# A rebuilt prologue: weight turns dealt out between the first batch's steps

## What was changed

One table, PROLOGUE, replaces the two halves of `first_half` and the block of weight turns between them. Every engine follows it: `a_weights g` is turn g with its copies, dealt between the a_ steps of batch 0. ScalarE waits for the memset of vx_a at its value copies only, and for that of vx_w at batch 0's b_values. In batch 0 the FP4 network uses the banks of `quad` instead of A0 and A1: tiles 0 and 2 use Q0 and Q1, tiles 1 and 3 use Q2 and Q3, and a tile waits for the product of the tile two before it. The first half of the hidden tiles is quantized in part before the last tile's product. Batch 1's a_turn, a_proj and a_scores 0 and 1 stand in the prologue, and the main part leaves them out. Six `a_fill` steps are products of the identity on TensorE whose results nobody reads (the function `fill`, unchanged, four matmuls of 512 columns in bf16).

```diff
         A_STEPS = [step[1:] for step in sorted(ORDER, key=lambda step: -step[0]) if step[1][0] == "a"]
 
+
+        PROLOGUE = [
+            (0, "a_turn"), (0, "a_proj", 0), (0, "a_proj", 1), (0, "a_weights", 2), (0, "a_weights", 3),
+            (0, "a_scores", 0), (0, "a_scores", 1), (0, "a_weights", 4), (0, "a_scores", 2), (0, "a_scores", 3),
+            (0, "a_weights", 5), (0, "a_weights", 6), (0, "a_state", 0), (0, "a_weights", 7), (0, "a_state", 1),
+            (0, "a_weights", 8), (0, "a_values", 0), (0, "a_values", 1), (0, "a_weights", 9), (0, "a_weights", 10),
+            (0, "a_y", 0), (0, "a_y", 1), (0, "a_weights", 11), (0, "a_y", 2), (0, "a_weights", 12), (0, "a_y", 3),
+            (0, "a_weights", 13), (0, "a_weights", 14), (0, "a_norm"), (0, "a_weights", 15), (0, "a_weights", 16), (0, "a_weights", 17),
+            (0, "a_normed"), (0, "a_fill", 1), (1, "a_turn"), (0, "a_quant"), (1, "a_proj", 0), (0, "a_fill", 0), 
+            (0, "a_turnq"), (0, "a_gate", 0), (0, "a_up", 0), (0, "a_gate", 1), (0, "a_up", 1), (0, "a_gate", 2),
+            (0, "a_up", 2), (0, "a_quanth", 0, 0), (0, "a_gate", 3), (1, "a_proj", 1), (0, "a_up", 3),
+            (0, "a_quanth", 0, 1), (0, "a_fill", 2), (0, "a_fill", 3), (0, "a_turnh", 0), (0, "a_quanth", 1, 0), (0, "a_quanth", 1, 1), (0, "a_fill", 4), (0, "a_fill", 5), (0, "a_turnh", 1),
+            (0, "a_down"), (0, "a_norm2"), (1, "a_scores", 0), (1, "a_scores", 1), (0, "a_normed2"),
+        ]
+        IN_PROLOGUE = {(name, *which) for j, name, *which in PROLOGUE if j == 1}
+
+        def prologue(steps):
+            for j, name, *which in PROLOGUE:
+                if name in steps:
+                    prologue_step(steps, j, name, which)
+
+        def prologue_step(steps, j, name, which):
+            steps[name](j, *which)
+
+        def ffn_bank(j, k):
+
+            return bank[k if j > 0 else {A0: Q0, A1: Q1}[k]]
+
+        def gate_banks(j, t):
+
+            return (ffn_bank(j, GATE_BANK), ffn_bank(j, UP_BANK)) if j > 0 or t % 2 == 0 else (bank[Q2], bank[Q3])
+
         def body(steps, i):
             for shift, name, *which in ORDER:
                 idx = i + shift
-                if name in steps and not (isinstance(idx, int) and (idx >= B or idx < (name[0] == "a"))):
+                early = idx == 1 and (name, *which) in IN_PROLOGUE
+                if name in steps and not early and not (idx >= B or idx < (name[0] == "a")):
                     steps[name](idx, *which)
 
         def all_bodies(steps):
             for i in range(B + 1):
                 body(steps, i)
-
-        def first_half(steps, j, late):
-
-            at = A_STEPS.index(("a_quant",)) + 1
-            for name, *which in A_STEPS[at:] if late else A_STEPS[:at]:
-                if name in steps:
-                    steps[name](j, *which)
 
         def since(eng, s, count):
 
...
+            def a_weights(j, g):
+                if g == HH_TURNED - 1:
+                    pool.wait_ge(w_turned, HH_TURNED)
+                    nc.gpsimd.memset(vx_w[:, :, :], 0.0).then_inc(vx_zero, 1)
+
+            STEPS = {"a_weights": a_weights, "a_norm": lambda j: rstd(j, 0), "b_norm": lambda i, half: rstd(i, 2, half), "a_norm2": lambda j: rstd(j, 1),
                      "d_norm": lambda i: rstd(i, 3), "d_normed": d_normed, "c_hidden": c_hidden}
             pool.wait_ge(zeroed, 2)
             pool.wait_ge(wq_step, 10)
             nc.gpsimd.memset(vx_a[:, :, :], 0.0).then_inc(vx_zero, 1)
-            first_half(STEPS, 0, late=False)
-            pool.wait_ge(w_turned, HH_TURNED)
-            nc.gpsimd.memset(vx_w[:, :, :], 0.0).then_inc(vx_zero, 1)
-            first_half(STEPS, 0, late=True)
...
                 act.wait_ge(p["qTa"], j + 1)
+                if j == 1:
+                    act.wait_ge(v["qx"], 10 * j)
                 for r in range(R):
                     act.activation(qx_a[:, :, r, :], by_chunk(bank[Q_BANK]), ACT.Copy,
...
                 act.wait_ge(p["vxa"], 2 * j + 2)
+                if j == 0:
+                    act.wait_ge(vx_zero, 1)
                 for m in range(M):
                     act.activation(own_head(vx_a, m), of_head(bank[VA_BANK], m), ACT.Copy).then_inc(a["vxa"], 1)
...
                 act.wait_ge(p["xqT"], j + 1)
-                act.activation(xqT[:, :], bank[TURNQ_BANK][:, :], ACT.Copy).then_inc(a["xqT"], 1)
+                act.activation(xqT[:, :], ffn_bank(j, TURNQ_BANK)[:, :], ACT.Copy).then_inc(a["xqT"], 1)
 
...
 
-            STEPS = {"a_turn": a_turn, "a_proj": a_proj, "a_values": a_values, "a_y": a_y, "a_turnq": a_turnq, "a_gate": a_gate, "a_turnh": a_turnh,
+            def a_weights(j, g):
+                turn_copies(g, g + 1)
+
+            STEPS = {"a_weights": a_weights, "a_turn": a_turn, "a_proj": a_proj, "a_values": a_values, "a_y": a_y, "a_turnq": a_turnq, "a_gate": a_gate, "a_turnh": a_turnh,
                      "b_turn": b_turn, "b_values": b_values, "b_turnqk": b_turnqk, "b_split": b_split, "b_turnm": b_turnm,
                      "b_score": b_score, "c_turn": c_turn, "c_gate": c_gate, "c_hidden": c_hidden, "d_hidden": c_hidden}
-            act.wait_ge(vx_zero, 1)
-            first_half(STEPS, 0, late=False)
-            turn_copies(EARLY_TURNS, len(turns))
-            act.wait_ge(vx_zero, 2)
-            first_half(STEPS, 0, late=True)
+            prologue(STEPS)
             all_bodies(STEPS)
...
                 pe.wait_ge(d_x, 16 * (j + 1))
+                if j == 1:
+                    pe.wait_ge(l_step[0], 1)
                 turn(bank[TURNA_BANK], lambda t: x_in[:, t, :], p["xTa"])
 
             def a_proj(j, part):
                 if part == 0:
                     pe.wait_ge(a["xTa"], j + 1)
-                    since(pe, l_step[1], 4 * j - 3)
+                    if j > 1:
+                        pe.wait_ge(l_step[1], 4 * j - 3)
                     for n in range(2):
...
                 pe.wait_ge(v["qx"], 10 * (j + 1))
-                turn(bank[TURNQ_BANK], lambda t: xq[:, t, :], p["xqT"])
+                turn(ffn_bank(j, TURNQ_BANK), lambda t: xq[:, t, :], p["xqT"])
 
             def a_gate(j, t):
+                if j == 0 and t == 0:
+                    pe.wait_ge(w_act, (len(turns) + 1) // 2)
+                    pe.wait_ge(w_dve, len(turns) // 2)
+                    pe.wait_ge(w_lo, len(lows))
                 if t == 0:
                     pe.wait_ge(a["xqT"], j + 1)
                     since(pe, l_step[2], 8 * j - 7)
-                else:
-                    pe.wait_ge(v["hid4"], NT * j + t)
+                elif j > 0 or t >= 2:
+                    pe.wait_ge(v["hid4"], NT * j + t - (j == 0))
+                gate, up = gate_banks(j, t)
                 lhs = xqT[:, t * P:(t + 1) * P]
-                pe.matmul(bank[GATE_BANK][:, 0:I4], lhs, gate_T[:, 0:I4], start=True, stop=True)
-                pe.matmul(bank[UP_BANK][:, 0:I4], lhs, up_T[:, 0:I4], start=True, stop=True).then_inc(p["gu"], 1)
+                pe.matmul(gate[:, 0:I4], lhs, gate_T[:, 0:I4], start=True, stop=True)
+                pe.matmul(up[:, 0:I4], lhs, up_T[:, 0:I4], start=True, stop=True).then_inc(p["gu"], 1)
 
...
 
-            STEPS = {"a_turn": a_turn, "a_proj": a_proj, "a_state": a_state, "a_values": a_values, "a_scores": a_scores,
+            def a_weights(j, g):
+                if g == EARLY_TURNS:
+                    pe.wait_ge(d_a1, 16 * LOADS["a1"])
+                    pe.wait_ge(d_ffn, 16 * LOADS["ffn"])
+                turn_weights(g, g + 1)
+
+            def a_fill(j, k):
+                fill(bank[C0])
+
+            STEPS = {"a_weights": a_weights, "a_fill": a_fill,
+                     "a_turn": a_turn, "a_proj": a_proj, "a_state": a_state, "a_values": a_values, "a_scores": a_scores,
                      "a_y": a_y, "a_norm": a_norm, "a_turnq": a_turnq, "a_gate": a_gate, "a_turnh": a_turnh, "a_down": a_down,
                      "b_turn": b_turn, "b_proj": b_proj, "b_values": b_values, "b_turnqk": b_turnqk, "b_max": b_max,
                      "b_turnm": b_turnm, "b_score": b_score, "b_weigh": b_weigh, "b_norm": b_norm,
                      "c_turn": c_turn, "c_gate": c_gate, "c_hidden": c_hidden, "d_hidden": c_hidden, "d_out": d_out,
                      "f_quad": f_quad, "f_ffn": f_ffn}
             pe.wait_ge(out0_copied, 1)
-            first_half(STEPS, 0, late=False)
-            pe.wait_ge(d_a1, 16 * LOADS["a1"])
-            pe.wait_ge(d_ffn, 16 * LOADS["ffn"])
-            turn_weights(EARLY_TURNS, len(turns))
-            pe.wait_ge(w_act, (len(turns) + 1) // 2)
-            pe.wait_ge(w_dve, len(turns) // 2)
-            pe.wait_ge(w_lo, len(lows))
-            first_half(STEPS, 0, late=True)
+            prologue(STEPS)
             all_bodies(STEPS)
 
 
```

(23 more changed lines are left out.)

## What the kernel has to compute

```python
def _L0_attn_ref(X, Wq, Wk, Wv, Wc, Ltri):
    ...
    KVc = jnp.cumsum(jnp.einsum('blhd,blhe->blhde', K, V), axis=1)
    Y = jnp.einsum('blhd,blhde->blhe', Q, KVc)
    ...
    Y = jnp.einsum('hed,blhd->blhe', Bm, Y)
    return Y.reshape(Bsz, Lq, Dm) @ Wc.T
def _L0_ffn_ref(x, w_gate, w_up, w_down):
    gate = fp4_linear(x, w_gate)            # fp4_linear quantizes x and w in blocks of 16
    y = fp4_linear(x, w_up)
    return fp4_linear(jax.nn.silu(gate) * y, w_down)
x = _layernorm(x + _L0_attn_ref(x, ...))
x = _layernorm(x + _L0_ffn_ref(x, ...))
x = _layernorm(x + _L1_attn_ref(x, ...))    # softmax over a window of 64
x = _layernorm(x + _L1_ffn_ref(x, ...))     # silu(w1)*w2, gelu(h1), gelu(h2), w3
```

## The kernel as it stood

| what | before |
|---|---|
| time, median of 3 | 894.45 us |
| the profiled execution | 894.78 us |
| its span | 893.0 us |
| busy: PE, DVE, ACT, POOL | 746.9, 531.4, 348.0, 119.9 us |
| PE busy and granted clock, 0 to 30 us | 9.69 us, full clock |
| PE busy and granted clock, 30 to 60 us | 19.44 us, 0.66 |
| PE busy and granted clock, 60 to 90 us | 17.81 us, 0.56 |
| PE busy and granted clock, 90 to 118 us | 12.92 us, 0.62 |
| PE busy and granted clock, 118 to 160 us | 34.58 us, 0.96 |
| DMA share, 10 to 20 us and 20 to 30 us | 0.88 and 0.01 |

### Its profile

The page is one execution under the profiler, slowest core; times in us unless marked ns, Lnnn a source line. Parts: engine busy times, 40 slices in busy tenths (PEclk is TensorE's granted clock), DMA queues, the critical chain, the costliest instruction groups (busy, mean ns, idle before and its releaser), DMA issues.

```text
span 893.0 us, 28135 instructions
## 1 busy us (share of the span) xinstructions
PE 746.9 (84%) x12995; PEld 567.9 (64%) x12995; DVE 531.4 (60%) x1049; ACT 348.0 (39%) x561; POOL 119.9 (13%) x138
## 2 busy tenths in 40 slices
PE   1647487989888898989988998989898989987796
PEld 1544365668766776668766777667666876665565
DVE  4244565684577575685568476776669467755330
ACT  1312143355235343345235443435344523522251
POOL 1000000030013101040013101130104001310122
PEclk9855599999999999999999999989999999999999
DMA  6000000000000000000000000000000000000000
GB/s 215 1 14 1 0 2 16 3 0 1 4 3 21 4 4 4 1 24 1 5 2 25 1 4 4 0 24 3 4 2 23 2 4 3 13 1 3 2 12 12
DMA packets 13494, 10.53 MB, mean 12 GB/s; under 512 B 753, under 2 KB 12097, under 8 KB 13377
## 3 DMA queue, kind: packets, MB, share of 16 engines
q1 hardware_dynamic: 13376, 8.74, 3.3%
HBM read 6.64 MB, written 2.10 MB: 10 GB/s over the span
## 4 chain that ended last, share of the span: by engine, by line
PE 58%; DVE 26%; ACT 8%; issue 4%; POOL 2%; SPq 1%; DMA 0%; POOLq 0%; DVEq 0%; ACTq 0%
PE bank L902 4%; PE bank L1144 3%; PE quad L1038 3%; PE bank L1148 3%; PE bank L1145 3%; PE bank L1155 3%; PE quad L1002 3%; PE bank L961 3%; PE bank L1082 3%; DVE hh_nat L608 2%; PE bank L942 2%; DVE shared L607 2%; PE bank L1125 2%; PE bank L943 2%; PE bank L919 2%
## 5 line engine op out<-in xcount | busy, mean ns | idle before, releaser
L1144 PE MATMUL bank<-hid_f,hh_T 128*128 128x512 f32 x256 | 109.6, 428 | 0.6
L1148 PE MATMUL bank<-hid_f,hh_T 128*128 128x512 f32 x256 | 104.6, 408 | 2.9 <-POOL hid_f L408 2.9
L1145 PE MATMUL bank<-hid_f,hh_T 128*128 128x512 f32 x256 | 104.2, 407 | 0.0
L401 POOL TENSOR_TENSOR ln_ve<-ln_mv,eps 128x4 f32<-128x4 f32 (+1 forms) x40 | 7.9, 198 | 571.8 <-DVE ln_mv L656 571.8
L750 DVE TENSOR_REDUCE max_w<-quad 128x16 f32<-128x1536 f32 x32 | 56.2, 1758 | 43.7 <-PE quad L1015 43.7
L408 POOL TENSOR_TENSOR hid_f<-shared,hid_f 128x512 fp32r<-128x512 f32 x32 | 52.5, 1647 | 163.3 <-ACT hid_f L537 163.3
L1148 PEld LDWEIGHTS bank<-hid_f,hh_T 128*128 128x128 f32 x256 | 50.8, 198 | 17.9 <-POOL hid_f L408 5.9
L1144 PEld LDWEIGHTS bank<-hid_f,hh_T 128*128 128x128 f32 x256 | 50.8, 199 | 13.6 <-ACT shared L541 3.9
L1145 PEld LDWEIGHTS bank<-hid_f,hh_T 128*128 128x128 f32 x256 | 50.9, 199 | 9.3
L953 PE MATMUL bank<-cst,hid_q 128*128 128x128 f32 (+1 forms) x96 | 17.5, 330 | 38.6 <-DVE hid_q L610 38.6
L476 ACT ACTIVATE shared<-bank 32x512 f32<-32x512 f32 x32 | 18.8, 588 | 61.3 <-PE bank L850 60.7
(11 more groups left out here) (206 smaller groups left out, 1737.1 us busy)
## 6 DMA issues: line engine op xcount, KB each, us to landing
x_in<-in_L_attn_X_dram SPq DMA_DIRECT2D x8, 256.0 KB, 2.8
hh_nat<-in_L_ffn_h_w_dram SPq DMA_DIRECT2D x2, 1024.0 KB
out_dram<-x_out SPq DMA_DIRECT2D x8, 256.0 KB, 2.4
shared_w<-in_L_ffn_w_w_dram SPq DMA_DIRECT2D x2, 256.0 KB
cst<-in_consts_dram SPq DMA_DIRECT2D x1, 436.0 KB, 3.3
x<-in_L_ffn_w_w_dram SPq DMA_DIRECT2D x1, 256.0 KB
yT_w<-in_L_attn_w_attn_dram SPq DMA_DIRECT2D x1, 192.0 KB, 2.5
shared_w<-in_L_ffn_w_down_dram SPq DMA_DIRECT2D x1, 176.0 KB, 2.4
```

Of the source, the lines that this page charges most:

```text
L1144: pe.matmul(ps, w[:, 0, k, :], x[:, 0, k, :], start=(k == 0), stop=False)
L1145: pe.matmul(ps, w[:, 1, k, :], x[:, 0, k, :], start=False, stop=False)
L1148: last = pe.matmul(ps, w[:, 0, k, :], x[:, 1, k, :], start=False, stop=(k == NK - 1))
```

## Timing with the edit

New time over old: 0.9679, so faster.

The changed kernel took 867.1 us (median of 4 runs, 862.28 to 868.21), the kernel before 894.8 us (median of 4, 893.9 to 895.98): a ratio of 0.9679, 95% interval 0.964 to 0.9718. The forecast was 865.5 us.

The account below looks back on a forecast made before the run. One chain of dependent steps was taken to bound the prologue, with TensorE at half clock for most of it. Terms: -9.4 -9 -5 -4 -2.5 +1 = -28.9, so 865.5 us, range 859 to 873.

Parts of the forecast that it names:

- The memset's wait: Prologue start: ScalarE starts near 11.4 us instead of 21.47, first scores come at 22.5 us instead of 31.88; -9.4 us.
- The dealt weight turns: Between quantizing and turning its result: 12 us of weight copies leave, 3 us are charged back; -9 us.
- the charge: From scores to norm, a 27 us stretch: the weight copies on VectorE and their transposes cost 3 us there.
- The gates and hidden tiles: Gates to second quantizing's end: four banks and early quantizing give -5 us, identity products holding the clock -4 us.
- the forecast's ceiling of 8 us: Gate and up products, turns and down projection shrink if the clock holds: at most -8 us, half taken.
- Batch 1's early steps: Second batch's turn, projections and two score groups: leaving the main loop's beginning gives -2.5 us, fitting into prologue waits +1.
- That the gain reaches the end: Main part: nothing after the prologue is touched, so the gain should reach the end; no separate size given.

## Afterwards

### Why the prediction came close, and which of its steps were wrong

**The outcome.** The time fell from 894.8 to 867.1 us, by 27.7, because work and waits left the prologue's single chain: batch 0 reached its second half (b_turn, the turning that opens layer 1's attention) at 87.42 us and not 117.44, 30.0 earlier. Undone or done one at a time, the parts give this:

| part | copy behind b_turn moves by | time of the run |
|---|---|---|
| ScalarE's wait for a memset moved, alone, in the kernel before | -10.7 us | 883.46 us against 893.6 |
| weight turns back in one block, in the changed kernel | +13.8 us | 878.2 us against 867.1 |
| identity products left out of the changed kernel | +2.1 us | 865.63 us against 867.1 |
| batch 1's steps back in the main part | +1.2 us | 866.01 us against 867.1 |

The main cause is the first two rows: the moved wait and the dealt weight turns give most of the 30.0 us. The rows can't be added up, though. With the turns in one block 2.6 us more lay between quantizing and the turning ahead of the gates than in the kernel before (20.05 against 17.42), since batch 1's first projections and four identity products stood behind the block. Read by stretches of the two traces, the change gave 9.3 us up to the scores, 11.5 from there to the turning ahead of the gates, 9.8 from that turning to the first quantizing of the hidden tiles, and took 0.6 back up to b_turn. Of the 9.8 the identity products and batch 1's early steps hold 2.4 and 2.3 us, each left out alone (9.45 and 9.40 us for the stretch against 7.08). The four banks and the early quantizing were never tried alone; the kernel before shows three waits of 1.11 us there for the product of the tile before. How the rest of the 9.8 is shared stays open.

**The memset's wait: right.** The forecast had ScalarE start some 10 us earlier and the first scores 9.4, behind two weight turns. Measured, 9.3 (31.88 to 22.61). With the wait alone moved, the scores came 10.5 us earlier and the kernel took 10.1 us less.

**The dealt weight turns: direction right, size wrong.** The forecast took 12 us out between quantizing and gates and charged 3 us for the sixteen turns in the attention stretch, -9. Measured, the shift grew from -9.3 at the scores to -20.8 ahead of the gates: -11.5. The mis-sized term is the charge. From scores to quantizing it took 27.0 us before and 27.6 with the turns dealt in, and 27.6 again with the turns taken out of it: they cost nothing there, and the two turns ahead of the scores 0.6 us (22.03 to 22.61). VectorE had idle time for the copies, and TensorE's granted clock went from 0.50 to 1.00 between 40 and 50 us, so that the old products gave back what the transposes took. The Trainium skill, "TensorE: Matmul & The Clock Gate", Part 1, "What's actually happening", says that "the default state is throttled, and activity releases the throttle"; the traces agree, with 0.52 and 0.50 between 30 and 50 us where the turns stood in a block and 1.00 where they were dealt.

**The gates and hidden tiles: right in sum.** Forecast -5 for banks and early quantizing and -4 of at most -8 for the clock. Measured, -9.3 between the turning ahead of the gates (-20.8) and the last hidden tiles' turning and b_turn (-30.2 and -30.0). All of it lies ahead of the hidden quantizing: from turning to quantizing it took 16.9 us before and 7.1 after, with pairs of gate products down from 1.54 to between 0.76 and 0.86 us. How much of it is the clock and how much the banks was not separated, so only the sum is confirmed. Nothing came from the tail, which the forecast's ceiling of 8 us had counted in: the down projection took 4.57 us before and 4.73 after, still at half clock, after a wait of TensorE of 4.05 us that the identity products ahead of it did not cover.

**Batch 1's early steps: wrong both ways.** The forecast had -2.5 us in the main part, since ScalarE's copies would no longer stand among batch 0's steps, and +1 in the prologue. In the main part they were off the chain: from b_turn to the first product of b_max it took 11.4 us before, 11.2 after, and 11.4 with the steps put back. In the prologue they cost nothing: without them b_turn came 1.2 us later, since the gates lost the full clock.

**That the gain reaches the end: wrong by 3.4 us.** The forecast argued that nothing behind the prologue is touched. The shift was -30.2 us at the first b_max, -27.7 at the first exponential, -26.6 at batch 1's b_turn and at the end. The step that failed is that an untouched main part also runs untouched. The traces show where most of it went.

First, TensorE stood in issue for 1.04 us in batch 1's a_y and for 2.01 us ahead of b_turnm behind it, where before there was one gap of 1.87 us in a_y: 1.2 us more. By their times these gaps are waits for instructions: in the six traces 81 of TensorE's 83 issue gaps of 0.3 us or more end 1.2 to 1.6 us after the end of a transfer of 16 KB of instructions. Without the identity products the 2.01 us gap is absent, and the first exponential comes at 123.31 us against 123.23, although b_turn is 2.1 us later: what those products earn in the prologue is lost again. That they cause the gap by moving where in TensorE's instruction stream the small products stand fits all six traces, since the three with 24 more products ahead of b_turnm have it and the three others don't; no run that shifts the stream alone was made, so this part is argued. The Trainium skill, "Runtime: NRT & Kernel Launch", "Instruction fetch mechanics", has each engine's instructions come in blocks by DMA with a cost "mostly hidden"; here it was hidden at most transfers, but not in stretches of small products, where a gap reached 2.01 us.

Second, products ran at a lower clock (the output projection of batch 1's linear attention took 1.65 us against 1.16).

Third, the last 1.1 us is one VectorE instruction, the last product of batch 1's first hidden quantizing. It took 2.00 us against 0.89, and the shift goes from -27.7 to -26.6 across it. In both kernels it starts 0.01 us behind a product on GpSimd, which took 1.26 us where it had taken 2.04. All five changed versions have the 2.00; why it fell this way was not tested.

The errors ran against each other. At b_turn the forecast's terms add to -26.4 us and the trace has -30.0; behind it the forecast had -2.5 and the trace has +3.4. That 865.5 was so near 867.1 is luck: a gain 3.6 us larger than forecast in the prologue, and a main part 5.9 us worse.

### What to carry to other kernels

In a prologue that is one chain, first look for a wait on a whole engine that only one late step needs: here it was one line and 10 us. Then move independent work (weight turns, the next batch's first products) into the waits of the chain; on TensorE it can be free twice over, since it raises the granted clock of the chain's own products. Products that compute nothing are worth little once real work stands in the waits: here 2 us at b_turn and none in the end. And a change ahead of a fully written-out main part can slow that part without touching it: here 3.4 us.

### What the runs showed of the hardware that was not expected

- By their times, TensorE's issue gaps are waits for instructions: 81 of 83 issue gaps in six traces end 1.2 to 1.6 us after a transfer of 16 KB of instructions. The 2.01 us gap ahead of b_turnm comes back in all three traces with the same products ahead of it (2.00 to 2.01). Others do not: in batch 0's a_y the changed kernel had three (1.67, 1.49 and 0.81 us), while two variants with the same instructions up to there had one each, of 0.56 and 0.36.
- The same VectorE product of 128x704 took 0.89 us in one trace and 2.00 in five, each time started within 0.01 us of a product on GpSimd, which took 2.04 us in the one and 1.26 in the five.
- A wait of 3.44 us ahead of the first hidden tiles' turning left the clock at full (six transposes in 0.88 us); one of 4.05 us ahead of the second left half (1.54 us), with eight identity products ahead of either.
- The kernel before ran between 890.6 and 899.04 us in seven runs on one chip. Differences of 1 to 2 us can't be read from times of this kernel, but the position of one instruction shows them, down to some 0.7 us (50.17, 50.05 and 49.46 us for one instruction behind the same code).
